# Value products of two heads in column halves; expert weights in one chain, copied by VectorE from a second half

### Which function is being tuned?

```python
# 1: causal attention, 16 heads of 64
scores = jnp.where(causal, -jnp.inf, einsum('bhqd,bhkd->bhqk', q, k) * scale)
out = einsum('bhqk,bhkd->bhqd', softmax(scores), v)
# 2: attention with rope, 16 heads on 4 key/value heads, then top-2 of 8 experts
topw, topi = jax.lax.top_k(rprobs, 2)       # wfull: weight of each token for each expert
for e in range(8):                          # FFN 2048
    g = jax.nn.silu(h @ w1.T) * (h @ w3.T)
    out = out + einsum('tf,hf->th', g, w2[e]) * wfull[:, e:e + 1]
# 3: RWKV time mixing (a scan over time);  4: top-1 LoRA expert FFN, 4096 wide
```

### What was edited?

**Attention.** Value blocks lose the column of ones. The two heads' value products of 64 columns go to the column halves of the array and to one PSUM tile, and two steps are done together. Four more products a pair of steps, with 32 columns of ones as weights, put the softmax sums into a second tile R at four column positions; even and odd key blocks have their own sums, added on VectorE ahead of the reciprocal.

**Expert stage.** The blocks run in one chain, in order of expert. TensorE reads weights from one half of a double buffer only. The next expert's four slabs (now 12,288 columns each, the three matrices together) are gathered into the other half, one a block (the rest at the expert's last block where it has fewer than four). After each slab's use VectorE copies 8192 and 4096 bf16 columns over it: from the other half where the expert changes, else, by a register's offset of zero or one span, from itself.

The routing computes the indices and offsets for this in a longer run of small VectorE operations.

```diff
+        for n in range(0, len(STEPS), 2):
+            slot = n + LAG + 2 if STEPS[n][2] == 0 and n > 0 else n + LAG + 1
             self.values.setdefault(slot, []).append(n)
-        for slot in self.values:
-            self.values[slot].sort()
-        self.last = len(STEPS) + LAG + 1
+        self.last = len(STEPS) + LAG + 2
...
-        un = [K.sb(es, f"{tag}_un{i}", [W1, 2 * CH], F32) for i in range(UNS)]
-        rb = [K.sb(es, f"{tag}_rb{i}", [HD, 2 * CH], F32) for i in range(2)]
-        rc = K.sb(es, tag + "_rc", [128, 32], F32)
+        un = [K.sb(es, f"{tag}_un{i}", [128, CH], F32) for i in range(UNS)]
+        sm = [K.sb(es, f"{tag}_sm{i}", [128, CH], F32) for i in range(2)]
+        rb = [K.sb(es, f"{tag}_rb{i}", [128, CH], F32) for i in range(2)]
+        rc = [K.sb(es, f"{tag}_rc{i}", [128, 32], F32) for i in range(2)]
+        ones = K.sb(es, tag + "_ones", [128, 32], BF16)
+        zeros = K.sb(es, tag + "_zeros", [128, 32], BF16)
...
-        O = [K.ps(es, f"{tag}_O{i}", [128, CH]) for i in range(2)]
+        O = K.ps(es, f"{tag}_O", [128, CH])
+        R = K.ps(es, f"{tag}_R", [128, CH])
...
-                        y.wait_ge(*o_out(2 * it + 2))
-                        y.dma_start(out=sums[it:it + 1, :], in_=un[it % UNS][HD:W1, :]).then_inc(s_st.h, 16)
-                    y.wait_ge(*s_st(4 * j + 4))
-                    y.dma_start(out=rc[:], in_=sums[4 * j:4 * j + 4, :].rearrange("a (b c) -> (a b) c", c=32)
-                                ).then_inc(s_ld.h, 16)
+                        y.wait_ge(*r_out(it + 1))
+                        for r in range(2):
+                            y.dma_start(out=sums[r][it:it + 1, :].rearrange("a (h c) -> (a h) c", h=2),
+                                        in_=sm[it % 2][64 * r:64 * r + 64:32, :]).then_inc(s_st[it % 2].h, 16)
+                    for i in range(2):
+                        y.wait_ge(*s_st[i](4 * j + 4))
+                    for r in range(2):
+                        y.dma_start(out=rc[r][:], in_=sums[r][4 * j:4 * j + 4, :].rearrange(
+                                        "a (b c) -> (a b) c", c=32)).then_inc(s_ld.h, 16)
...
-                    for i in plan.values.get(n, ()):
-                        j, qc, kb = STEPS[i]
-                        it, c0 = j * NCH + qc, col_of(i)
-                        t.wait_ge(*ex_done(i + 1))
-                        if diagonal(i):
-                            t.wait_ge(*mask_done(DIAG[i + 1]))
-                        for hp in range(2):
-                            if kb == 0 and it > 0:
-                                t.wait_ge(*o_out(2 * it - 1 + hp))
-                            hb = (kb * nv + (2 * j + hp) // group) * W1
-                            mm = t.matmul(O[hp][0:W1, c0:CH], vaug[:, hb:hb + W1],
-                                          E[i % RING][:, hp * CH + c0:(hp + 1) * CH],
-                                          start=(kb == 0), stop=(kb == 4 * qc + 3))
+                    for a in plan.values.get(n, ()):
+                        j, qc, kb = STEPS[a]
+                        it, last = j * NCH + qc, 4 * qc + 3
+                        t.wait_ge(*ex_done(a + 2))
+                        if diagonal(a):
+                            t.wait_ge(*mask_done(DIAG[a + 2]))
+                        if kb == 0 and it > 0:
+                            t.wait_ge(*o_out(it))
+                        for i in (a, a + 1):
+                            for hp in range(2):
+                                hb = ((kb + i - a) * nv + (2 * j + hp) // group) * HD
+                                c0 = col_of(i)
+                                t.matmul(O[64 * hp:64 * hp + 64, c0:CH], vals[:, hb:hb + HD],
+                                         E[i % RING][:, hp * CH + c0:(hp + 1) * CH],
+                                         start=(kb + i - a == 0), stop=(kb + i - a == last), tile_position=(0, 64 * hp))
+                        if kb == 0 and it > 0:
+                            t.wait_ge(*r_out(it))
+                        if kb == 0 and qc == 0:
+                            for hp in range(2):
+                                t.matmul(R[64 + 32 * hp:96 + 32 * hp, :], zeros[:],
+                                         E[a % RING][:, hp * CH:(hp + 1) * CH],
+                                         start=True, stop=False, tile_position=(0, 64 + 32 * hp))
+                        for i in (a, a + 1):
+                            r = i - a
+                            c0 = col_of(i)
+                            for hp in range(2):
+                                p = 64 * r + 32 * hp
+                                mm = t.matmul(R[p:p + 32, c0:CH], ones[:], E[i % RING][:, hp * CH + c0:(hp + 1) * CH],
+                                              start=(kb == 0 and (r == 0 or qc > 0)), stop=(kb + 1 == last),
+                                              tile_position=(0, p))
                         mm.then_inc(av_done.h, 1)
...
-                        for hp in range(2):
-                            v.tensor_copy(out=un[it % UNS][:, hp * CH:(hp + 1) * CH],
-                                          in_=O[hp][0:W1, :]).then_inc(o_out.h, 1)
+                            v.wait_ge(*norm_done(it - UNS + 1))
+                        v.tensor_copy(out=un[it % UNS][:], in_=O[:]).then_inc(o_out.h, 1)
+                        if it >= 2:
+                            v.wait_ge(*s_st[it % 2](2 * (it // 2)))
+                        v.tensor_copy(out=sm[it % 2][:], in_=R[:]).then_inc(r_out.h, 1)
...
+    def place(self):
+        return self.all[:, self.o + NBLK:self.o + 2 * NBLK]
+
+    def place_of(self, m):
+        return self.all[0:1, self.o + NBLK + m:self.o + NBLK + m + 1]
+
+    def widx(self, c, m):
+        o = self.o + 2 * NBLK + c * (NBLK - 1) + m
+        return self.all[:, o:o + 1]
+
+    def widxs(self, c):
+        o = self.o + 2 * NBLK + c * (NBLK - 1)
+        return self.all[:, o:o + NBLK - 1]
+
+    def first(self):
+        return self.all[:, 250:251]
...
-                nxt(v.tensor_copy(out=Rt.xidx[:], in_=fx[:]))
-                nxt(v.tensor_tensor(out=chg[:, 1:NBLK], in0=ej[:, 1:NBLK], in1=ej[:, 0:NBLK - 1], op=ALU.is_equal))
-                nxt(v.tensor_scalar(out=chg[:, 0:1], in0=ej[:, 0:1], scalar1=0.0, scalar2=None, op0=ALU.is_equal))
-                nxt(v.memset(chg[:, NX_BLK:NX_BLK + 1], 0.0))
-                nxt(v.tensor_scalar(out=fy[:], in0=ej[:], scalar1=128.0, scalar2=pcol, op0=ALU.mult, op1=ALU.add))
-                nxt(v.scalar_tensor_tensor(out=fy[:], in0=chg[:], scalar=BIG, in1=fy[:], op0=ALU.mult, op1=ALU.add))
-                nxt(v.tensor_copy(out=Rt.widx[:], in_=fy[:]))
+                nxt(v.tensor_copy(out=Rt.xidxs(), in_=fx[:]))
+                nxt(v.tensor_scalar(out=fx[:, 0:1], in0=ej[:, 0:1], scalar1=0.0, scalar2=BIG,
+                                    op0=ALU.is_equal, op1=ALU.mult))
+                nxt(v.scalar_tensor_tensor(out=fx[:, 0:1], in0=ej[:, 0:1], scalar=128.0, in1=fx[:, 0:1],
+                                           op0=ALU.mult, op1=ALU.add))
+                nxt(v.tensor_scalar(out=fx[:, 0:1], in0=fx[:, 0:1], scalar1=pcol, scalar2=None, op0=ALU.add))
+                nxt(v.tensor_copy(out=Rt.first(), in_=fx[:, 0:1]))
+                nxt(v.tensor_scalar(out=nj[:], in0=nj[:], scalar1=128.0, scalar2=pcol, op0=ALU.mult, op1=ALU.add))
+                nxt(v.tensor_scalar(out=bj[:], in0=bj[:], scalar1=1.0 / 128, scalar2=None, op0=ALU.mult))
+                nxt(v.tensor_scalar(out=lj[:], in0=lj[:], scalar1=-1.0, scalar2=None, op0=ALU.add))
+                for c in range(4):
+                    nxt(v.scalar_tensor_tensor(out=fx[:], in0=lj[:], scalar=float(c), in1=bj[:], op0=ALU.min,
+                                               op1=ALU.is_equal))
+                    nxt(v.tensor_scalar(out=fx[:], in0=fx[:], scalar1=-BIG, scalar2=BIG, op0=ALU.mult, op1=ALU.add))
+                    nxt(v.tensor_tensor(out=fx[:], in0=fx[:], in1=nj[:], op=ALU.add))
+                    nxt(v.tensor_copy(out=Rt.widxs(c), in_=fx[:, 0:NBLK - 1]))
+                nxt(v.tensor_scalar(out=fx[:], in0=bj[:], scalar1=0.0, scalar2=float(shift),
+                                    op0=ALU.is_gt, op1=ALU.mult))
+                nxt(v.tensor_copy(out=Rt.place(), in_=fx[:]))
...
+                def slab(place, c, index, sig):
                     g.indirect_dma_start(
...
+                        out=ws[:, place + c * SLABC:place + (c + 1) * SLABC], out_offset=None, in_=Z["wsl"][c],
+                        in_offset=bass.IndirectOffsetOnAxis(ap=index, axis=0),
+                        bounds_check=last_w, oob_is_err=False).then_inc(sig.h, 16)
+
+                def next_slab(m, c):
+                    if m < NBLK - 1:
+                        if m > 0:
+                            g.wait_ge(*cp13(4 * (m - 1) + c + 1))
+                            g.wait_ge(*cp2(4 * (m - 1) + c + 1))
+                        slab(0, c, Rt.widx(c, m), w_ld[c])
 
```

(155 more changed lines are left out.)

137 lines of the change are left out of this document (47 added, 90 removed).

### What did one profiled run look like?

How to read it: one execution, slowest core, us unless ns; L and a number is a source line. 1 busy time by engine, 2 the same in 40 slices (tenths; PEclk the granted TensorE clock), 3 DMA queues, 4 the chain that set the end, 5 groups by cost and what they waited for, 6 DMA issues and landing times. The chain is left out here.

```text
span 4031.6 us, 41947 instructions; the slowest of 8 cores (3950.1 to 4031.6 us)
## 1 busy us (share of the span) xinstructions
PE 2655.0 (66%) x13472; PEld 1142.5 (28%) x13472; DVE 1314.2 (33%) x1939; ACT 1338.1 (33%) x1852; POOL 723.9 (18%) x637
## 2 busy tenths in 40 slices
PE   5999737899625329669489977302242424499999
PEld 2333213333112114234144433100010101233443
DVE  3344436455312201112012111476535345300111
ACT  3677625677512102112012211331332333322221
POOL 0000001333100514235245533000211110000000
PEclk9999968999867669889799988656676768699999
DMA  6100154100296494963942557520000003460111
GB/s 142 38 23 23 33 142 161 33 23 28 53 192 111 64 187 67 174 117 56 197 78 35 89 97 147 177 86 8 8 16 8 16 8 120 117 144 32 42 42 37
DMA packets 107937, 319.88 MB, mean 79 GB/s; under 512 B 51710, under 2 KB 52350, under 8 KB 96448
## 3 DMA queue, kind: packets, MB, share of 16 engines
q0 software_dynamic: 64000, 183.11, 25.3%
q1 hardware_dynamic: 43728, 134.07, 10.9%
HBM read 1176.96 MB, written 76.21 MB: 311 GB/s over the span
## 5 line engine op out<-in xcount | busy, mean ns | idle before, releaser
L1989 PE MATMUL C_pmm<-C_xk,C_wk 128*128 128x512 bf16 x256 | 76.9, 473 | 438.1 <-DMA C_wk<-c_wkT 438.1
L1514 PE MATMUL M_ps<-B_wsx,M_xT 128*128 128x512 bf16 x1280 | 298.8, 387 | 80.6 <-DMA B_wsx<-b_w,R_widx 77.2
L1582 DVE TENSOR_TENSOR M_gb<-M_sil,M_ps 128x512 bf16<-128x512 f32 x156 | 107.3, 688 | 695.4 <-PE M_ptg L1525 497.1
L1550 ACT ACTIVATE M_sil<-M_ps 128x512 f32<-128x512 f32 x156 | 93.2, 597 | 655.3 <-PE M_ps L1514 490.2
L391 ACT ACTIVATE B_E<-B_S 128x1024 bf16<-128x1024 f32 (+1 forms) x320 | 275.7, 898 | 79.1 <-PE B_S L349 74.4
L391 ACT ACTIVATE A_E<-A_S 128x1024 bf16<-128x1024 f32 (+1 forms) x320 | 277.0, 897 | 75.0 <-PE A_S L349 71.4
L1514 PE MATMUL M_ps<-B_wsy,M_xT 128*128 128x512 bf16 x1216 | 275.1, 379 | 0.0
L1840 PE MATMUL D_psi<-D_U,D_wi 128*128 128x512 bf16 x1024 | 245.1, 382 | 18.8 <-DMA D_wi<-d_wiT 18.8
L1856 PE MATMUL D_pso<-D_wo,D_inter 128*128 128x512 bf16 x1024 | 221.7, 379 | 0.0
L1556 ACT ACTIVATE M_gT<-M_ptg 128x512 bf16<-128x512 bf16 x156 | 93.1, 597 | 319.5 <-PE M_ptg L1525 315.8
L1514 PEld LDWEIGHTS M_ps<-B_wsx,M_xT 128*128 128x128 bf16 x1280 | 127.2, 100 | 240.2 <-issue 97.2
(11 more groups left out here) (296 smaller groups left out, 4359.5 us busy)
## 6 DMA issues: line engine op xcount, KB each, us to landing
xm<-J_x SPq DMA_DIRECT2D x48, 512.0 KB, 3.0
J_x<-xm SPq DMA_DIRECT2D x32, 512.0 KB, 5.3
H_x<-xin SPq DMA_DIRECT2D x16, 512.0 KB, 3.7
A_rb<-z_rcps SPq DMA_DIRECT2D x32, 256.0 KB, 3.8
J_x<-xin SPq DMA_DIRECT2D x16, 512.0 KB, 5.2
z_r<-J_ru SPq DMA_DIRECT2D x16, 512.0 KB, 2.7
B_rb<-z_rcps SPq DMA_DIRECT2D x32, 256.0 KB, 3.8
W_r<-z_r SPq DMA_DIRECT2D x16, 512.0 KB, 14.6
```

The source lines that it names most:

```text
L1514: mm = t.matmul(ps[s % 2][:], xT[:, dt * 128:(dt + 1) * 128], ws[p][:, o:o + CH], start=(dt == 0), stop=(dt == NDT - 1))
L1550: s.activation(out=sil[:], in_=ps1[k % 2][:], func=AF.Silu).then_inc(sil_done.h, 1)
L1582: v.tensor_tensor(out=gb[s % 2][:], in0=sil[:], in1=ps3[s % 2][:], op=ALU.mult).then_inc(g_done.h, 1)
L1989: mm = t.matmul(pmm[c % 2][:], w[:, di * 128:(di + 1) * 128], src[:, di * T + c * CH:di * T + (c + 1) * CH], start=(di == 0), stop=(di == ...
```

### How fast was the old version?

| what | us |
|---|---|
| times (three executions) | 4052.7, 4155.4, 4023.7 |
| profiled execution, span of the slowest core (core 3) | 4031.6 |
| spans of the eight cores | 3950.1 to 4031.6 |
| TensorE busy | 2655.0 (66%) |
| VectorE busy, ScalarE busy, GpSimd busy | 1314.2, 1338.1, 723.9 |
| first attention, ScalarE exponentials (320 steps) | 277.0 |
| second attention, ScalarE exponentials (320 steps) | 275.7 |
| expert stage: products from, last scaled output | 1384.7, 2551 |
| 1800 to 1900 us: TensorE busy 100.00 (542 products), clock | 1.00 |
| 1900 to 2000 us: TensorE busy 51.26 (265 products), clock | 0.79 |
| the same two stretches, share of the DMA engines | 0.26, 1.02 |

### What was expected?

TensorE was taken to set the pace in both changed places; attention 0, expert stage -170 and routing +8 us took 4053 to about 3890 us, with 8 chances in 10 for 3780 to 4030 us.

### Faster or slower?

The edit cost 3.8% of the run time.

The changed kernel took 4181 and 4199 us: 1.038 times the kernel before, 95% interval 1.019 to 1.056. (Here and in what follows, executions in which one die ran at a lower clock are left out, two of four of this kernel.) 3890 us had been forecast.

What follows compares the result with a forecast made beforehand.

Steps and rivals of the forecast that it cites:

- Attention at no gain: Attention: two steps take 2.58 us before and again after the change; gain counted as 0, give or take 30 us.
- nine product slots and six changes of form: Attention, two steps after: nine 512-column product times of 0.22 us, six passages into or out of half-height form at 0.1.
- The copies' price: Expert stage: VectorE's copy of 49,152 bf16 columns a block, 3.5 us a slab, 14 us a block.
- their collision with GpSimd: Expert stage: GpSimd's seven gathers may collide with VectorE's copies; 25 us a block taken, against 22.1 undisturbed.
- VectorE at 20 of 22 us: Expert stage: copies, 5 us of present work and the register load keep VectorE busy 20 of 22 us.
- The strongest way to the other side: Expert stage: copies at two columns a cycle, block 32 us, stage 1250, whole about 4150; slower by over 2%: 0.10.
- One chain gathers a slab a block, so most of the waits go: Expert stage: most of 300 us of waits and low clock goes; 975 us plus 20 of stalls, 170 us saved.
- The routing chain's 8 us: Routing: the longer chain of small operations for indices and offsets costs 8 us.
- 4053 - 170 + 8: Whole kernel: time before, less the expert stage's saving, plus the routing chain's cost, about 3890 us.

### Why was the prediction wrong?

**The main cause lies in a line that the prediction didn't price.** The prediction added up attention, expert stage and routing, and gave nothing to the rest of the program. The kernel became slower because its program object was exchanged, `Bacc` for `Bass`, which was needed for an operand whose place is read from a register. That puts 353 loads of ScalarE's function tables into the program, two for every Ln and Exp pair of a layernorm, where the trace before had 27. The old kernel with this one exchange took 1.033 times as long (interval 1.029 to 1.037), the whole change 1.038. One added instruction that loads the set with both functions took the changed kernel from 4181-4199 to 3970-3979 us (1.038 to 0.988), and the old kernel with the exchange from 4156-4160 to 3979-3986 us: the 312 loads that went had cost about 175 us in the old kernel and 215 in the changed one. They did not hide, though ScalarE was busy for only 33% of the span before: in the first join it waits for VectorE's statistics, and VectorE waits for its result (37.4 us for one of the two layernorms, 0.7 before), so that two loads of 1.283 us stand in each layernorm's chain on a tile, and the join grew from 231 to 280 us. The Trainium skill, ScalarE: Activation LUTs, under "What ACT_TABLE_LOAD costs", measures about 1283 ns a load; the trace agrees, 1283 ns in every row. The Trainium skill, ScalarE: Activation LUTs, under "Table sets: the hidden batching unit", has one set with exp and ln; the trace with that set loaded first agrees, with 8 loads where 256 stood.

**Attention at no gain was right.** The sum was nine product slots and six changes of form, 2.58 us for two steps, as before. The trace after has 2.60 us. The two attentions' medians went from 353.0 and 357.6 us to 359.4 and 350.6; in the old kernel with `Bacc` alone they were 351.1 and 350.6, so the edit itself cost 8 us in the first and nothing in the second.

**The copies' price was nearly right, their collision with GpSimd was real and harmless.** Estimated were 3.5 us a slab, from a 512-column copy and four columns a cycle; measured were 2.29 and 1.22 us for the two. VectorE at 20 of 22 us was estimated and 18 measured (82.9 of 100 us). The strongest way to the other side, copies at two columns a cycle, did not happen. GpSimd's gathers did grow from 1.00 to 1.92 us, and its adding scatters from 1.62 to 3.07; with copies of 64 columns they were back at 1.00 and 1.62. Yet with no transfers under way a block took 22.0 us with this collision, the pace of the products, and not the 25 us that had been taken because of it.

**"One chain gathers a slab a block, so most of the waits go" failed.** This step was to bring 170 us and brought none: on the slowest cores the expert stage took 1164 us before and 1161 after, at the median of the cores 1119 and 1138. The prediction took one slab a block of 22 us to be slow enough to hide, and set no transfer time against the time that a slab is given. But the gather may start only when the copies of the same slab one block earlier are done, and the copy of its own block waits for its landing, also where that copy reads nothing from there. In the trace a gather was issued 10 to 13 us ahead of its copy in a block without transfers, and a slab needed 19.9 us alone and up to 49 where three were issued within 10 us: VectorE waited 28 times for 11.4 us, 319 us in all. With transfers that move nothing the stage fell from 1160 to 858 us, and the kernel to 3891 us even with the 353 table loads (that this is the forecast's number is chance). So the waits of TensorE for token rows became waits of VectorE for weights, then of TensorE for VectorE.

**The routing chain's 8 us** can't be read off: against the old kernel with the same program object the output and routing stage was 6 us longer with the table loads (324.9 against 318.6) and 17 us shorter without them (290.4 against 306.9).

**The sum.** 4053 - 170 + 8 was to be 3890. Term by term: attention about 0, as forecast; the expert stage about 0 instead of -170, since the old kernel with `Bacc` and the shared tables (0.987 of before) is as fast as the changed one with them (0.988); table loads +175 to +215; and the rest of `Bacc`'s program -1.3%, some -50 us. The last two were on no bill at all. From the 4038 us that the kernel before took beside the changed one (mean of 4024 and 4053) this makes 4163 to 4203; 4181 and 4199 were measured.

### What carries over to other kernels?

An exchange of the object that builds the program is a change to every stage: count the table loads in the two programs before pricing the stages that the text speaks of, and where Ln and Exp alternate, load the set that has both. For a double buffer, compare the transfer with the time between "the place is free" and "the first instruction that waits for it", not with the whole period; a wait that is only needed in one block of five but stands in all of them makes every late transfer a stall (no run here loosens that wait; transfers that move nothing bound its worth at 302 us). An engine at a third of the span can still be on the chain of a stage: the 312 loads, 400 us of ScalarE, cost 175 us of the old kernel's time although the engine had idle time in plenty.

### What did the runs show of the hardware?

- Copies of 8192 bf16 columns from SBUF to SBUF on VectorE took 2.29 us, of 4096 columns 1.22 us, of 64 columns 0.21 us. The two long ones give 3.8 columns a ns and 0.15 us fixed.
- While such copies run, an indirect DMA issued by GpSimd takes 1.92 us instead of 1.00, and with no transfers to wait for (copies back to back) 2.42 us; the scatter that adds takes 3.07 and 3.40 us instead of 1.62. Copies of 64 columns bring both back to the value of before. Single gathers took 0.99 us with no copy beside them and up to 3.30 beside one; three of one block (started at 2456.12, 2461.03 and 2465.89 us) ended 0.12 to 0.13 us after the end of a copy. The Trainium skill, SBUF — State Buffer, under "SBUF: two separate sides", has VectorE and GpSimd share a pair of ports under an exclusive lock: while VectorE runs a 2-port operation, GpSimd is locked out and cannot write descriptors. These values agree. VectorE's copies stayed at 2.29 us.
- Four products of 32 columns at four column positions, and two of 64 at two, each took the time of one (0.33 us for the four with a change of form, 0.56 us for two such pairs).
